# A third state buffer and a rotated order of scan and products in an eight-batch hybrid kernel

## The chip, the cores and the metric

The kernel runs on one core of one Trainium2 chip. The metric is the device time of one execution in microseconds (us). Engines are named as in the profile: PE (TensorE), DVE (VectorE), ACT (ScalarE), POOL (GpSimd), SP (SyncE).

## The reference, cut to what matters

The input is x of 8 batches, 1024 tokens, 128 channels, in float32. Four blocks follow one another, each added to x and each fed with a layer-normalised x: a selective state-space block, a mixture of experts, a token-statistics attention, and the same mixture of experts again. The change touches the first:

```python
delta = softplus(xp[..., :1] * dt_w[:, 0] + dt_b)     # 256 inner channels
dA = exp(delta[..., None] * A)                        # 16 states
dBx = delta[..., None] * Bm[:, :, None, :] * xs[..., None]
def step(h, inp):
    h = dA_t * h + dBx_t
    return h, einsum('bdn,bn->bd', h, C_t)
```

So each of the 8 batches needs, for each of 16 states n, a scan over the 1024 tokens of 256 channels, whose input is delta*xs times a row of B and whose output is multiplied by a row of C and summed over the states. The expert block takes the top 2 of 8 experts with a hidden width of 256; the kernel computes all 8 and weighs them.

## The kernel before

The channels lie on the 128 partitions, in two halves (`DH` = 2), and the 1024 tokens along the free axis in two halves of 512 (`TH` = 2). The kernel is software-pipelined over steps i = 0 to 10. In step i batch i goes through its 16 states, batch i+1 is prepared ("prep": normalise, convolution, delta, B and C), batch i-1 gets its first expert block (h items, experts in the A slots), batch i-2 its attention (m items), and batch i-3 its second expert block (experts in the B slots). `has(i, k)` says whether batch i-k exists. A step has eight slots, B0 to B3 and A0 to A3, of two states each, and every engine has its own hand-written order in them. Steps 8 to 10 have no states. Steps 3 to 6 have all the work.

For state n (running number j = 16 b + n) DVE executes:

- `times_b`: `hs = du * B`, two instructions, one for each token half. B comes from a PSUM bank that PE fills by a matmul (`spread`, L1270) which copies one row over all partitions.
- `scan`: two scans (L908) over `hs` with the decay `dA`, which ACT makes (`decay`, L561).
- `times_c`: `hs = hs * C`, two instructions, C again from such a bank.

Then POOL issues an accumulating DMA of 1 MB that adds `hs` to `ypost` (`sum_states`, L444). The adds of a batch follow one another (`hc_added`). There are two state buffers, so `times_b` of j waits for the add of j-2 (L893). There are three PSUM banks for the spreads; a use u of them waits until use u-3 was read. PE issues one spread in each of the eight units of a slot, one use ahead, between expert matmuls (two `expert_in` in units 0 to 3, one `expert_out` in units 4 to 7). At a new step it issues uses 0 and 1 of the batch together, and both wait until every use of the batch before was read.

ACT does in each slot eight gelus (L605, each frees an expert bank), then loads another table and does `weigh_expert` 0, a decay, `weigh_expert` 1 and 2, a decay, and `weigh_expert` 3 (L597), with prep and attention items between. POOL's order in a slot is: add of state 2s, expert adds 0 and 1, (delta adds), add of state 2s+1, expert adds 2 and 3, (delta adds).

delta = relu + log(1+e) + (e - ((1+e)-1)), with e = exp(-|raw|), is put together by three accumulating DMAs of 1 MB (`add_delta`, L435). In slot A1 ACT makes e (`prep_soft`, L534) and then its logarithm (L536). The first add (A1, first half) takes the logarithm, the second (A1, second half) takes e, the third (A2, first half) takes minus ((1+e)-1), which DVE (`prep_one`, L882, between the two states of A2) and ACT (`sign_rest`, L541) make. `prep_du` (L886, in A3) and the first decay of the next batch (in A3 on ACT, ahead of `weigh_expert` 1) wait for all three.

In B0 DVE has for the batch before: `gate_y` (L928), `residual` 0 (L937) after `prep_norm`, and, at the start of B1, `residual` 1. PE's `project` 1 (L1282) lies between the two residuals: it uses the PSUM bank that `residual` 0 empties, and fills it for `residual` 1.

Of the kernel before, what the change touches and what calls it, by code (L numbers as in the profile page):

```python
# [29 lines left out]
P = 128  # L30
# [8 lines left out]
def hybrid_kernel(nc, x, ln_g, ln_b, in_w, conv_w, conv_b, xproj_w, dt_w, dt_b, A_log, D, out_w,  # L39
# [20 lines left out]
    with ctx:  # L60
# [36 lines left out]
        du = [sb(f"du{i}", [P, DH, T]) for i in range(2)]  # L97
# [6 lines left out]
        hs = [sb(f"hs{i}", [P, DH, T]) for i in range(2)]  # L104
# [17 lines left out]
        wch = sb("wch", [P, T])  # L122
        wsq = sb("wsq", [P, T])
# [116 lines left out]
        BC_USES = 2 * TH * NS  # L240
# [27 lines left out]
        assert NS == 2 * len(SLOTS)  # L268

# [131 lines left out]
        def _(pool):  # L401
# [35 lines left out]
            def sum_states(b, q, n):  # L437

                if n == 0:
                    pool.wait_ge(yinit, b + 1)  # L440
                pool.wait_ge(bc_free, 1 + BC_USES * b + 2 * TH * (n + 1))
                if NS * b + n > 0:
                    pool.wait_ge(hc_added, 16 * (NS * b + n))
                nc.gpsimd.dma_start(ypost[q][:, :, :], hs[n % 2][:, :, :], accum_op=ALU.add).then_inc(hc_added, 16)  # L444
# [12 lines left out]
            def step(q, i):  # L457
                for s, slot in enumerate(SLOTS):
                    mslot = attention_slot(i, s)
                    f, g, experts = slot_group(i, slot)  # L460
                    for j in range(2):
# [7 lines left out]
                        if slot == "A2" and j == 0 and has(i, -1):  # L469
                            add_delta(i + 1, 1 - q, 2)  # L470
# [5 lines left out]
        def _(act):  # L476
# [55 lines left out]
            def prep_soft(b, q):  # L532
                act.wait_ge(prep_free, 1 + PREP_USES * (b - 1) + P_Z)
                nc.scalar.activation(soft[:, :, :], soft[:, :, :], ACT.Exp, scale=-1.0).then_inc(m_act, 1)  # L534
                act.wait_ge(m_act, b + 1)
                nc.scalar.activation(du[q][:, :, :], soft[:, :, :], ACT.Ln, bias=1.0).then_inc(soft_ready, 1)  # L536

            def sign_rest(b, q):

                act.wait_ge(soft_one, b)  # L540
                nc.scalar.activation(du[q][:, :, :], du[q][:, :, :], ACT.Copy, scale=-1.0).then_inc(rest_signed, 1)  # L541
# [8 lines left out]
            def decay(b, q, n):  # L550
# [7 lines left out]
                ahead = 2 if q == 0 and n < 2 else 3  # L558
                if j >= ahead:
                    act.wait_ge(scanned, j - (ahead - 1))  # L560
                nc.scalar.activation(dA[(n + q) % 3][:, :, :], delta[q][:, :, :], ACT.Exp,  # L561
# [90 lines left out]
            def head_softplus(th):  # L652
# [12 lines left out]
                logd = nc.scalar.activation(du[0][:, :, cols], soft[:, :, cols], ACT.Ln, bias=1.0)  # L665
# [47 lines left out]
            def step(q, i):  # L713
                h, m, p = has(i, 1), has(i, 2), has(i, -1)
                for s, slot in enumerate(SLOTS):
# [53 lines left out]
                    for n in (2 * s + 2, 2 * s + 3):  # L769
# [39 lines left out]
        def _(dve):  # L809
# [16 lines left out]
            def newton(step, r, q, t):  # L826

                step(nc.vector.tensor_tensor(t, r, r, ALU.mult))
                step(nc.vector.tensor_tensor(t, t, q, ALU.mult))
                step(nc.vector.tensor_scalar(t, t, -0.5, 1.5, ALU.mult, ALU.add))  # L830
                step(nc.vector.tensor_tensor(r, r, t, ALU.mult))

            def stats(step, src, stat, mu, var, t):
# [4 lines left out]
                nc.vector.tensor_tensor(mu, stat[:, :, 1], stat[:, :, 4], ALU.add)  # L838
                step(nc.vector.tensor_tensor(t, stat[:, :, 1], stat[:, :, 4], ALU.subtract))
                nc.vector.tensor_tensor(var, stat[:, :, 2], stat[:, :, 5], ALU.add)  # L840
                step(nc.vector.tensor_tensor(t, t, t, ALU.mult))
                nc.vector.tensor_scalar(mu, mu, 0.5, None, ALU.mult)
# [36 lines left out]
            def prep_one(b, q):  # L879

                dve.wait_ge(delta_added, 16 * (3 * (b - 1) + 1))
                nc.vector.tensor_scalar(du[q][:, :, :], soft[:, :, :], 1.0, -1.0, ALU.add, ALU.add).then_inc(soft_one, 1)  # L882
# [588 lines left out]
```

## Time and profile before

| | |
|---|---|
| median of 3 runs | 1926.06 us (1924.34 to 1926.14) |
| profiled execution | 1925.91 us, its span 1924.2 us |
| DVE busy | 1551.8 us (81%) |
| PE busy | 1545.9 us (80%) |
| ACT busy | 1295.3 us (67%) |
| granted PE clock, mean | 0.881 |
| first and last scan start | 64.1 and 1655.6 us |

The span is the time from the first to the last instruction in the profile. Busy shares are means over stages that differ, so the stage has to be read before a share means anything. Idle time of an engine counts only where that engine is what the others wait for.

### The profile page before, as it was taken

To read this page: it belongs to the slowest core of one execution; us is meant where nothing else is said; L and a number is where in the kernel's file an instruction comes from. 1 tells how busy PE (TensorE), PEld (TensorE's weight loads), DVE (VectorE), ACT (ScalarE), POOL (GpSimd) and SP (SyncE) were. 2 spreads that over 40 slices of the span, in tenths; PEclk is the share of its full clock that TensorE was granted. 3 is DMA by queue.
4 is the path that set the end of the run, shared out by engine and by line. 5 is a ranking of instruction groups with operands and counts; after the bars stand their busy time and mean duration, and the time that the engine had idled before them with its cause. 6 is when DMAs were issued, how large, how long until landed. Compare 5 with 4: busy or idle time off the path is not lost. (4 is left out here: it accounts for less than half of the span.)

```text
span 1924.2 us, 21299 instructions
## 1 busy us (share of the span) xinstructions
PE 1545.9 (80%) x7346; PEld 989.4 (51%) x7346; DVE 1551.8 (81%) x2280; ACT 1295.3 (67%) x2333; POOL 349.1 (18%) x420
## 2 busy tenths in 40 slices
PE   6364257856687899889988899879998887999998
PEld 2121033533265655556554656556565655677776
DVE  3999899889998979899898989898898999623130
ACT  3434425772487668776877768776878776776866
POOL 0001000220022112211222221212212221222222
PEclk9576567976798899899998999899998999999999
DMA  3356545784478667776778667966777776643334
GB/s 90 66 119 139 116 101 106 150 168 88 90 143 167 124 121 145 151 143 126 153 147 165 118 126 146 175 126 127 145 150 143 148 153 127 127 77 66 66 72 83
DMA packets 86698, 240.06 MB, mean 125 GB/s; under 512 B 7565, under 2 KB 34240, under 8 KB 67520
## 3 DMA queue, kind: packets, MB, share of 16 engines
q0 software_dynamic: 58320, 223.37, 61.1%
q1 hardware_dynamic: 28272, 15.34, 2.7%
q8 instruction: 59, 0.97, 0.2%
q14 instruction: 47, 0.39, 0.1%
HBM read 11.14 MB, written 4.19 MB: 8 GB/s over the span
## 5 line engine op out<-in xcount | busy, mean ns | idle before, releaser
L908 DVE TENSOR_TENSOR_SCAN hs<-dA,hs 128x1024 f32<-128x1024 f32 x256 | 572.5, 2278 | 4.2 <-ACT dA L561 1.2
L1310 PE MATMUL ffn_bank<-fnT,w1s 128*128 128x512 f32 x928 | 501.3, 661 | 74.4 <-ACT wout_tmp L597 44.0
L1322 PEld LDWEIGHTS ffn_bank<-w2s,hid 128*128 128x128 f32 x3328 | 418.1, 198 | 31.0 <-issue 22.0
L1322 PE MATMUL ffn_bank<-w2s,hid 128*128 128x128 f32 x3328 | 417.8, 281 | 0.0
L1270 PE MATMUL bc_bank<-bcs,sel 96*128 96x512 bf16 x512 | 224.4, 445 | 238.2 <-DVE hs L919 184.0
L605 ACT ACTIVATE hid<-ffn_bank 128x512 f32<-128x512 f32 x464 | 266.0, 598 | 145.3 <-PE ffn_bank L1310 144.3
L898 DVE TENSOR_TENSOR hs<-du,bc_bank 128x1024 f32<-128x1024 f32 x256 | 301.4, 1214 | 72.5 <-DMA ypost<-hs 48.2
L455 POOL DMA_DIRECT2D xres<-wout_tmp x256 | 240.6, 996 | 606.7 <-ACT wout_tmp L597 557.5
L1310 PEld LDWEIGHTS ffn_bank<-fnT,w1s 128*128 128x128 f32 x928 | 186.4, 210 | 291.0 <-issue 147.2
L919 DVE TENSOR_TENSOR hs<-hs,bc_bank 128x1024 f32<-128x1024 f32 x256 | 301.9, 1218 | 19.5 <-PE bc_bank L1270 15.7
L597 ACT ACTIVATE wout_tmp<-ffn_bank,wt 128x128 f32<-128x128 f32 x832 | 235.1, 382 | 88.6 <-PE ffn_bank L1322 86.3
L444 POOL DMA_DIRECT2D ypost<-hs x128 | 116.8, 913 | 907.1 <-DVE hs L919 751.0
L561 ACT ACTIVATE dA<-delta,Aneg 128x2048 f32<-128x2048 f32 x128 | 256.6, 2012 | 18.2 <-DVE hs L908 13.4
L1270 PEld LDWEIGHTS bc_bank<-bcs,sel 96*128 96x128 bf16 x512 | 53.9, 106 | 371.1 <-DVE hs L919 199.9
L1238 PE MATMUL prep_bank<-xnT,tapw 128*128 128x512 f32 x224 | 118.2, 676 | 0.0
L627 ACT ACT_TABLE_LOAD x75 | 96.2, 1283 | 2.1 <-PEq L1461 0.8
L1322 PE MATMUL bc_bank<-w2s,hid 128*128 128x128 f32 x768 | 89.8, 275 | 0.0
L497 ACT ACTIVATE ypost<-prep_bank,cols 128x512 f32<-128x512 f32 x28 | 19.2, 687 | 104.5 <-PE prep_bank L1238 104.4
L1322 PEld LDWEIGHTS bc_bank<-w2s,hid 128*128 128x128 f32 x768 | 87.7, 192 | 0.0
L726 ACT ACT_TABLE_LOAD x64 | 82.1, 1283 | 1.1
L597 ACT ACTIVATE wout_tmp<-bc_bank,wt 128x128 f32<-128x128 f32 x192 | 54.9, 368 | 38.6 <-PE bc_bank L1322 37.9
L1238 PEld LDWEIGHTS prep_bank<-xnT,tapw 128*128 128x128 f32 x224 | 49.1, 223 | 55.7 <-issue 54.8
(190 smaller groups left out, 1388.3 us busy)
## 6 DMA issues: line engine op xcount, KB each, us to landing
ypost<-hs POOLq DMA_DIRECT2D x128, 1024.0 KB, 7.3
xres<-wout_tmp POOLq DMA_DIRECT2D x256, 256.0 KB, 5.7
delta<-du POOLq DMA_DIRECT2D x14, 1024.0 KB, 7.8
delta<-soft POOLq DMA_DIRECT2D x7, 1024.0 KB, 12.7
piX<-in_x SPq DMA_DIRECT2D x8, 512.0 KB, 6.1
xres<-in_x SPq DMA_DIRECT2D x8, 512.0 KB, 6.0
out<-xres SPq DMA_DIRECT2D x8, 512.0 KB, 3.2
w1s<-in_w SPq DMA_DIRECT2D x1, 1024.0 KB, 6.7
```

The source lines that it names most:

```text
L444: nc.gpsimd.dma_start(ypost[q][:, :, :], hs[n % 2][:, :, :], accum_op=ALU.add).then_inc(hc_added, 16)
L455: nc.gpsimd.dma_start(xb[:, half(th), :], wout_tmp[v][:, :, :], accum_op=ALU.add).then_inc(xr_added[th], 16)
L561: nc.scalar.activation(dA[(n + q) % 3][:, :, :], delta[q][:, :, :], ACT.Exp, scale=Aneg[:, n:n + 1]).then_inc(dA_ready, 1)
L597: last = nc.scalar.activation(wout_tmp[v][:, tb, :], ffn_bank[bank][:, tb * C:(tb + 1) * C], ACT.Copy, scale=wt[f][:, th * QB + tb, e:e + 1])
L605: nc.scalar.activation(hid[:, u // FC, u % FC, :], ffn_bank[bank][:, :], ACT.Gelu).then_inc(ffn_free[bank], 1)
L898: nc.vector.tensor_tensor(hs[n % 2][:, :, cols], du[q][:, :, cols], bc_bank[u % 3][:, :].unsqueeze(1).to_broadcast([P, DH, BANK]), ALU.mul ...
L908: last = nc.vector.tensor_tensor_scan(h[:, dh, :], dA[(n + q) % 3][:, dh, :], h[:, dh, :], 0.0, ALU.mult, ALU.add)
L919: nc.vector.tensor_tensor(h[:, :, cols], h[:, :, cols], bc_bank[u % 3][:, :].unsqueeze(1).to_broadcast([P, DH, BANK]), ALU.mult).then_inc( ...
L1238: last = nc.tensor.matmul(prep_bank[:, :], tapw[:, tap, dh * P:(dh + 1) * P], xnT[:, th * BANK + tap:th * BANK + tap + BANK], start=(tap = ...
L1270: nc.tensor.matmul(bc_bank[u % 3][:, :], sel[:, j:j + 1].to_broadcast([3 * NBC, P]), bcs[:, q, th * BANK:(th + 1) * BANK], start=True, sto ...
L1310: nc.tensor.matmul(ffn_bank[bank][:, :], w1s[:, e, fc * P:(fc + 1) * P], fnT[f][:, th * BANK:(th + 1) * BANK], start=True, stop=True).then ...
L1322: last = nc.tensor.matmul(ffn_bank[bank][:, tb * C:(tb + 1) * C], hid[:, v, fc, tb * P:(tb + 1) * P], w2s[:, e, fc, :], start=(fc == 0), s ...
```

## The change

There are three state buffers instead of two. To make room there is one `du` instead of two, and the intermediate of delta moves to `aux`, which shares its place with the attention's `wch` and `wsq`. On DVE the order around a state becomes scan n, `times_b` of n+1, `times_c` of n. The uses of the three PSUM banks are numbered through the whole kernel in that order. DVE's other items are put where as many spreads have been consumed as before. For `delta` the first add now takes e and the second the logarithm; the logarithm is made later on ACT, and the third add is issued half a slot later. `newton` has three instructions instead of four and `stats` one fewer.

```diff
-        du = [sb(f"du{i}", [P, DH, T]) for i in range(2)]
+        du = sb("du", [P, DH, T])
-        hs = [sb(f"hs{i}", [P, DH, T]) for i in range(2)]
+        hs = [sb(f"hs{i}", [P, DH, T]) for i in range(3)]
+        aux = sb("aux", [P, 2, T])
+        wch, wsq = aux[:, 0, :], aux[:, 1, :]
+        def b_use(j, th):
+            return th if j == 0 else 2 * TH * j - TH + th
+        def c_use(j, th):
+            return 2 * TH * j + (2 * TH if j < NS * NB - 1 else TH) + th
...
             def add_delta(b, q, part):
-                if part == 0:
-                    pool.wait_ge(soft_ready, b + 1)
-                else:
+                if part > 0:
                     pool.wait_ge(delta_added, 16 * (3 * (b - 1) + part))
-                if part == 2:
-                    pool.wait_ge(rest_signed, b)
-                src = soft if part == 1 else du[q]
+                pool.wait_ge((m_act, soft_ready, rest_signed)[part], b if part == 2 else b + 1)
+                src = soft if part == 0 else aux
...
-                        if slot == "A2" and j == 0 and has(i, -1):
+                        if slot == "A2" and j == 1 and has(i, -1):
                             add_delta(i + 1, 1 - q, 2)
...
+            def prep_log(b, i):
                 act.wait_ge(m_act, b + 1)
-                nc.scalar.activation(du[q][:, :, :], soft[:, :, :], ACT.Ln, bias=1.0).then_inc(soft_ready, 1)
+                if has(i, 2):
+                    act.wait_ge(side_full, side_use(i, S_AOUT[TH - 1]) + 1)
+                nc.scalar.activation(aux[:, :, :], soft[:, :, :], ACT.Ln, bias=1.0).then_inc(soft_ready, 1)
...
-                        if slot == "A2" and n % 2 == 0 and p:
+                        if slot == "A2" and n % 2 == 1 and p:
                             sign_rest(i + 1, 1 - q)
                     if experts:
                         weigh_expert(i, f, g, 3)
+                    if slot == "A1" and p:
+                        prep_log(i + 1, i)
...
             def newton(step, r, q, t):
                 step(nc.vector.tensor_tensor(t, r, r, ALU.mult))
-                step(nc.vector.tensor_tensor(t, t, q, ALU.mult))
-                step(nc.vector.tensor_scalar(t, t, -0.5, 1.5, ALU.mult, ALU.add))
-                step(nc.vector.tensor_tensor(r, r, t, ALU.mult))
+                step(nc.vector.scalar_tensor_tensor(out=t, in0=t, scalar=-0.5, in1=q, op0=ALU.mult, op1=ALU.mult))
+                step(nc.vector.scalar_tensor_tensor(out=r, in0=t, scalar=1.5, in1=r, op0=ALU.add, op1=ALU.mult))
...
             def times_b(b, q, n):
-                if j >= 2:
-                    dve.wait_ge(hc_added, (j - 1) * 16)
+                if j >= 3:
+                    dve.wait_ge(hc_added, (j - 2) * 16)
...
+                def opening(i, s):
+                    slot, mslot = SLOTS[s], attention_slot(i, s)
+                    if slot == "B0" and has(i, -1):
+                        prep_stats(m_step, i + 1)
+                    if mslot == "B3" and has(i, 2):
+                        for th in range(TH):
+                            dve.wait_ge(xr_added[th], adds_done(i - 1, 0, GROUPS - 1, GE - TH + th))
+                        norm_stats(a_step, xres[(i - 2) % 3])
+                    if slot == "A0" and has(i, -1):
+                        prep_rest(i + 1, (i + 1) % 2, 0)
+                    if slot == "B1" and has(i, 1):
+                        residual(i, 1)
...
                     state(scan, n0)
-                    if slot == "B0" and h:
-                        gate_y(i, q1)
-                    state(times_c, n0)
+                    state(times_b, n0 + 1)
-                    if slot == "A2" and p:
-                        prep_one(i + 1, q1)
-                    state(times_b, n1)
+                    state(times_c, n0)
+                    if slot == "B0" and h:
+                        gate_y(i, q1)
...
                     state(scan, n1)
                     if slot == "B0" and p:
                         prep_norm(m_step, i + 1, q1)
-                    if slot == "B0" and h:
-                        residual(i, 0)
+                    if slot == "A2" and p:
+                        prep_one(i + 1, q1)
...
-                    state(times_c, n1)
+                    state(times_b, n1 + 1)
+                    if slot == "B0" and h:
+                        residual(i, 0)
...
+                    if s + 1 < len(SLOTS):
+                        opening(i, s + 1)
+                    elif i + 1 < NB + 3:
+                        opening(i + 1, 0)
+                    state(times_c, n1)
...
-            def spread(b, q, n, k):
+            def spread(u):
-                pe.wait_ge(bc_free, 1 + BC_USES * b + max(u - 2, 0))
+                pe.wait_ge(bc_free, 1 + max(u - 2, 0))
...
-                        ahead = 8 * s + unit + AHEAD
+                        ahead = 8 * len(SLOTS) * i + 8 * s + unit + AHEAD
```

## Rows read from the trace of the kernel before

**Rows 1.** Stretches: length, busy PE, PEld, DVE, ACT, POOL, clock, DMA share, GB/s.

```profile
61.70:226.00 164.30, 78.43 (x136) 24.01 (x136) 156.53 (x129) 76.64 (x70) 16.41 (x19) 0.62 0.58 119
...
1047.00:1259.00 212.00, 184.85 (x916) 120.89 (x916) 192.51 (x283) 160.27 (x291) 43.75 (x51) 0.93 0.73 142
...
1662.00:1924.00 262.00, 252.19 (x1515) 188.30 (x1513) 59.42 (x246) 187.72 (x454) 55.56 (x66) 0.99 0.43 77
```

**Rows 2.** Waits of DVE from 61 to 1662 us: total us, times, longest.

```profile
DVE hs L898 <- DMA ypost<-hs: 48.2, 14, 5.6
DVE hs L898 <- PE bc_bank L1270: 24.0, 14, 4.0
DVE hs L919 <- PE bc_bank L1270: 15.7, 10, 2.2
```

**Rows 3.** Timeline of DVE in step 0: start, length, instruction.

```profile
64.11 4.47 DVE L908 TENSOR_TENSOR_SCAN hs<-dA,hs 128x1024 f32<-128x1024 f32 x2
68.62 2.35 DVE L919 TENSOR_TENSOR hs<-hs,bc_bank 128x1024 f32<-128x1024 f32 x2
70.89 2.35 DVE L898 TENSOR_TENSOR hs<-du,bc_bank 128x1024 f32<-128x1024 f32 x2
73.27 4.47 DVE L908 TENSOR_TENSOR_SCAN hs<-dA,hs 128x1024 f32<-128x1024 f32 x2
77.67 0.15 DVE L828 TENSOR_TENSOR mt<-mr 128x16 f32<-128x16 f32 x1
```

**Rows 4.** Groups of instructions on DVE: one of the four instructions of `newton`.

```profile
L830 DVE TENSOR_SCALAR ft<-ft 128x8 f32<-128x8 f32 x24 | 4.1, 172 | 0.8
```

**Rows 5.** Timeline of DVE, slot A3 of step 5 to step 6.

```profile
1242.21 1.22 DVE L919 TENSOR_TENSOR hs<-hs,bc_bank 128x1024 f32<-128x1024 f32 x1 [0.77 <-PE bc_bank L1270]
...
1247.51 2.35 DVE L898 TENSOR_TENSOR hs<-du,bc_bank 128x1024 f32<-128x1024 f32 x2 [2.90 <-DMA ypost<-hs]
...
1264.26 4.47 DVE L908 TENSOR_TENSOR_SCAN hs<-dA,hs 128x1024 f32<-128x1024 f32 x2
```

**Rows 6.** Timeline of PE in the same stretch: uses 59 and 61, step boundary.

```profile
1237.66 4.08 PE L1310 MATMUL ffn_bank<-fnT,w1s 128*128 128x512 f32 x4 [2.51 <-ACT wout_tmp L597]
1241.54 0.63 PE L1270 MATMUL bc_bank<-bcs,sel 96*128 96x512 bf16 x1
...
1246.39 0.38 PE L1270 MATMUL bc_bank<-bcs,sel 96*128 96x512 bf16 x1
...
1259.08 1.01 PE L1270 MATMUL bc_bank<-bcs,sel 96*128 96x512 bf16 x2 [4.73 <-DVE hs L919]
```

**Rows 7.** Timeline of ACT in the same stretch.

```profile
1236.42 1.19 ACT L597 ACTIVATE wout_tmp<-ffn_bank,wt 128x128 f32<-128x128 f32 x4
...
1249.70 2.01 ACT L561 ACTIVATE dA<-delta,Aneg 128x2048 f32<-128x2048 f32 x1
...
1259.39 3.19 ACT L580 ACTIVATE xres<-xres,xscale 128x128 f32<-128x128 f32 x8
```

**Rows 8.** Timeline of DVE, slots B0 and B1 of step 5.

```profile
1052.77 4.47 DVE L908 TENSOR_TENSOR_SCAN hs<-dA,hs 128x1024 f32<-128x1024 f32 x2
...
1076.13 0.69 DVE L937 TENSOR_TENSOR xres<-xres,side_bank 128x512 f32<-128x512 f32 x1 [1.34 <-PE side_bank L1282]
...
1081.73 4.47 DVE L908 TENSOR_TENSOR_SCAN hs<-dA,hs 128x1024 f32<-128x1024 f32 x2
```

**Rows 9.** Timeline of PE: `project` 1 of step 5.

```profile
1072.55 3.48 PE L1282 MATMUL side_bank<-outw,ypost 128*128 128x128 f32 x16 [1.89 <-DVE xres L937]
```

**Rows 10.** DMA from issue to landing, us: state adds, second delta add, all delta adds.

```profile
ypost<-hs POOLq DMA_DIRECT2D x128, 1024.0 KB, 7.3
...
delta<-soft POOLq DMA_DIRECT2D x7, 1024.0 KB, 12.7
...
DMA to landing us min/median/max: 7.0/8.2/14.1
```

**Rows 11.** Waits of PE in step 5: the attention's normalised tile.

```profile
PE side_bank L1290 <- DVE fn L949: 0.6, 1, 0.6
```

More of the change, by code:

```diff
@@ L239, in hybrid_kernel @@
         N_LOADS = 16
[L240 removed]
+        SPREADS = 2 * TH * NS * NB
         P_CONV = TH
@@ L556, in decay @@
                 j = NS * b + n
[L558 to L561, printed above, removed]
+                if j >= 3:
+                    act.wait_ge(scanned, j - 2)
+                nc.scalar.activation(dA[j % 3][:, :, :], delta[q][:, :, :], ACT.Exp,
                                      scale=Aneg[:, n:n + 1]).then_inc(dA_ready, 1)
@@ L1061, in head_delta @@
                 cols = slice(th * BANK, (th + 1) * BANK)
-                d, e, s = delta[0][:, :, cols], soft[:, :, cols], du[0][:, :, cols]
+                d, e, s = delta[0][:, :, cols], soft[:, :, cols], aux[:, :, cols]
                 if th == 0:
@@ L1075, in head_delta @@
                 dve.wait_ge(delta_ready, th + 1)
-                last = nc.vector.tensor_tensor(du[0][:, :, cols], d, ypost[0][:, :, cols], ALU.mult)
+                last = nc.vector.tensor_tensor(du[:, :, cols], d, ypost[0][:, :, cols], ALU.mult)
                 if th == TH - 1:
@@ L1094, in _ @@
             head_delta(1, head_split)
+            times_b(0, 0, 0)
             def step(q, i):
@@ L1102, in state @@
                 def state(part, n):
-                    if has(i, 0):
+                    if has(i, 0) and n < NS:
                         part(i, q, n)
+                    if has(i, 0) and n == NS and p:
+                        part(i + 1, q1, 0)
+                def opening(i, s):
[10 more added lines that the diff above has]
+                        residual(i, 1)
                 for s, slot in enumerate(SLOTS):
@@ L1108, in step @@
                     n0, n1 = 2 * s, 2 * s + 1
-                    if slot == "B0" and p:
-                        prep_stats(m_step, i + 1)
-                    if mslot == "B3" and m:
-                        for th in range(TH):
-                            dve.wait_ge(xr_added[th], adds_done(i - 1, 0, GROUPS - 1, GE - TH + th))
-                        norm_stats(a_step, xm)
-                    if slot == "A0" and p:
-                        prep_rest(i + 1, q1, 0)
-                    if slot == "B1" and h:
-                        residual(i, 1)
-                    state(times_b, n0)
+                    if (i, s) == (0, 0):
+                        opening(0, 0)
                     if mslot == "A2" and m:
@@ L1435, in step @@
                     for unit in range(8):
-                        ahead = 8 * s + unit + AHEAD
-                        uses = range(AHEAD + 1) if ahead == AHEAD else range(ahead, min(ahead + 1, BC_USES))
-                        if has(i, 0):
-                            for use in uses:
-                                spread(i, q, use // (2 * TH), use % (2 * TH))
+                        ahead = 8 * len(SLOTS) * i + 8 * s + unit + AHEAD
+                        first = 0 if ahead == AHEAD else ahead
+                        for use in range(first, min(ahead + 1, SPREADS)):
+                            spread(use)
                         if experts and unit < 4:
```

63 lines of the change are left out of this document (34 added, 29 removed).

## The prediction

> **What bounds the kernel now.** I read the stretches of busy time first, then DVE's waits, then the timelines of DVE, PE and ACT over one full step. States run up to about 1662 us. In step 0 DVE is busy 156.5 of 164.3 us and PE half of that: DVE alone sets the pace. In step 5 DVE is busy 192.5 of 212 us, PE 184.9, ACT 160.3: three engines near full, so each wait has to be placed. Behind the states PE is busy 252 of 262 us and nothing here touches its work [rows 1].
>
> DVE waits for two things at its states: for the add that frees a state buffer, 48.2 us, and for spreads, 24.0 and 15.7 us [rows 2]. The first is what the change removes by name. The question is what is late next.
>
> The timelines of step 5 answer it. Between the first normalised tile for the expert block (slot B2) and the end of A3, PE hardly waits for DVE. Its only wait there that I count is 0.6 us for the attention's tile [rows 11]. It runs in a loop with ACT: experts fill banks, gelus and `weigh_expert` empty them. In A3 PE waits 2.51 us for the last `weigh_expert` of A2 and only then, at 1241.54, gets to spread use 59, and at 1246.39 to use 61 [rows 6]. DVE took use 59 at 1242.21, after a wait of 0.77 for PE, and two instructions later stood 2.90 us for a state add [rows 5]. So the add's wait in A3 runs beside PE's and ACT's own lateness. Take it away and DVE meets the spread's wait. From the step boundary to B1 it is the reverse: PE waits 4.73 us at the boundary [rows 6] and 1.89 for the residual [rows 9]; DVE leads there.
>
> **The change part by part.**
>
> *Order of the state.* Before, a product that needs the scan starts 0.04 us after the scan's end (64.11 + 4.47 = 68.58, then 68.62) and a scan starts 0.03 after its product (70.89 + 2.35 = 73.24, then 73.27). An instruction that needs nothing of the one before starts 0.08 before its end (68.62 + 2.35 = 70.97, then 70.89) or 0.07 (73.27 + 4.47 = 77.74, then 77.67) [rows 3]. The new order has no dependent neighbours in a state: 0.11 us less for each such pair, at most two in a state. Counted in the order of the code, other items already stand between in 4 of step 0's 32 pairs and in 14 of 32 in a full step, so 28 and 18 pairs are left. Lengths between starts in what follows: scan 4.39, product 2.27.
>
> The Trainium skill ("VectorE: DVE Perf Modes", section on the DRAIN you can't avoid) says that the next operation does not start until the pipe is empty, and that a semaphore between them costs nothing extra. By it the new order gives nothing of its own; the four gaps above say 0.11 us.
>
> *Smaller chains.* One instruction of `newton` lasts 0.17 us [rows 4] and with its wait about 0.21 us from start to start; two instructions become one and two become one, and with one fewer in `stats` I take 0.5 us for a normalisation (0.42 + 0.08). A full step has four.
>
> *The third buffer.* `times_b` of j now waits for the add of j-3, issued a scan, two products and a scan earlier: 4.39 + 2.27 + 2.27 + 4.39 = 13.3 us and more, against 9.2 before. An add lands in 7.3 us alone [rows 10], but one behind another took 12.7 [rows 10], still inside. So I expect the 48.2 us of these waits to go.
>
> *What that is worth in step 0.* There DVE is alone on the path: 5.6 us of add wait (the longest of all, in its last state [rows 2]), 28 pairs by 0.11 = 3.1, 0.5 for the normalisation. Against it: the logarithm's add is now the second and `prep_one` waits for it. By 7.3 us for the first and 5.4 for each next in the queue (my estimate from 7.3 alone and 12.7 for a second one behind it [rows 10]) it lands 1.2 us late. Step 0: 5.6 + 3.1 + 0.5 - 1.2 = 8.0 us.
>
> *What it is worth at the end of a full step.* I let PE and ACT stand and put DVE on their times. Use 61 is ready at 1246.39 + 0.38 = 1246.8 [rows 6]. Then comes that half of `times_c` of state 14 (1.2), scan 15 (4.39), `prep_du` (2.3), `times_b` of the next state (2.27), `prep_stats` (2.9), `times_c` of 15 (2.27): the next batch's first scan starts at 1262.1 instead of 1264.26 [rows 5]. The gain is 2.1, rounded to 2.0, not 5.7 of add waits: the rest becomes waits for uses 57, 59 and 61.
>
> *The step boundary on PE.* The numbering through the kernel takes PE's 4.73 us wait away [rows 6]. I cost that at nothing: ACT is busy without a gap up to the end of `scale_x` at 1262.6 [rows 7], so no gelu frees a bank before, and PE would fill three banks and stand. If ACT were not late there, it could be up to 4.7.
>
> *The residuals, a loss.* Before, scan 0 to scan 2 took 1081.73 - 1052.77 = 28.96 us, `times_c` of state 1 stood between the residuals and DVE still waited 1.34 for `project` 1 [rows 8]. Now residual 0 and residual 1 are neighbours, and the whole `project` (3.48 us at the clock it had [rows 9], about 3.6 with its hand-over) is a wait. Summed up: scan 4.39, b 2.27, c 2.27, `gate_y` 2.25, scan 4.39, `prep_norm` 2.86, b 2.27, residual 0.71, wait 3.6, residual 0.73, c 2.27, `norm_stats` 2.53 = 30.5. So 1.6 us are lost here in each of steps 1 to 7. In steps whose `project` ran at full clock both sides shrink alike.
>
> *Rest of a step.* Slot B1 gives back 0.4 (two pairs, part of a shorter `newton`) before PE enters B2, and the attention's tile comes earlier by the 0.5 that PE waited [rows 11]. In B2 to A0 PE sets the pace and faster DVE is worth nothing.
>
> *The moved logarithm and third add.* ACT does the same work; `weigh_expert` 1 to 3 in A1 come 1.8 us sooner, but the gelus behind them do not. The third add is issued in POOL's order behind `weigh_expert` 3, which ends at 1236.42 + 1.19 = 1237.6. Before it in the queue stand the add of state 13 and two expert adds; by the rates above it lands near 1248.2. The first decay of the next batch, which waits for it with `weigh_expert` 1 to 3 behind it on ACT, starts at 1249.70 [rows 7]. Hidden, by 1.5 us. I take nothing, and keep the other end below.
>
> **Sum.** Step 0: 8.0. Steps 1 and 2, where DVE leads in all of B: 2.0 - 1.6 + 1.4 (eight more pairs and a normalisation) = 1.8 each, 3.6. Steps 3 to 6: 2.0 - 1.6 + 0.4 + 0.5 = 1.3 each, 5.2. Step 7 has no preparation and DVE leads throughout: 19 pairs outside B0 give 2.1, three normalisations 1.5, part of its spread waits 1.0 (an estimate), residuals -1.6: 3.0. The tail: 0. Together 19.8 us. The profiled execution took 1925.9 (1.7 outside its span), the median is 1926.1, so one sum does for both: 1906 us.
>
> **The rivals.**
>
> *DVE is the bound all along.* Its busy time is the highest of all engines in step 5. Then all counts: add waits 48.2, 162 pairs by 0.11 = 17.8, 27 normalisations by 0.5 = 13.5, less seven residuals 11.2 and 1.2: 67 us, 1859. Against it: uses 59 and 61 come late for a reason DVE has no part in [rows 6].
>
> *Slower: the third delta add is late.* Place: the next batch's first decay on ACT in A3, with PE and ACT the tight loop. There are 1249.7 - 1237.9 = 11.8 us for it. Delta adds landed in 7.0 to 14.1 us [rows 10]. At 14.1 it costs 2.3 us in each of 7 batches, 16 us, and gives 1922. From 11.8 + 19.8/7 = 14.6 us it eats the whole gain; at 16.5 us, if it shares the queue with state 14 as well, 4.7 x 7 = 33 and 1939.
>
> *The order gives nothing of its own.* The 0.11 may belong to kinds of instruction, not to dependence. Then 3.1 in step 0, about 1 in each of steps 1 and 2, 0.5 in each of 3 to 6 and 2.1 in step 7 fall away, 9 us: 1915. The start at 77.67 right behind a scan speaks against it [rows 3]. This is what the DRAIN rule of the Trainium skill would make.
>
> *The change does not show.* If each steady step loses in B0 what it wins in A3 and `prep_one` waits more in step 0, the sum is near 3 us: within 0.2%.
>
> **How the numbers follow.** Forecast 0.64, DVE bound 0.10, late add 0.12, order worth nothing 0.08, no change 0.06. About 0.2% (4 us) is what a measurement of this kernel can tell from no change. Faster by more: 0.64 + 0.10 + 0.08 = 0.82, same 0.06, slower 0.12. The forecast's own range is 1890 to 1920: steady steps between -1 and +4 us each, the boundary's 4.7 partly won. To leave out 2 in 10, I go from 1881 (half of the way to the DVE-bound case) to 1922 (the late add at the slowest landing seen).
>
> **What the profile after would show.** The waits of `times_b` for `ypost` near zero; waits of DVE for spreads clearly above 40 us, most of them in A3; the wait of L937 near 2 to 4 us in each of seven steps, against 1 now; step 0 about 8 us shorter, full steps about 1 us; no dependent gap of 0.04 behind a scan; ACT's decay without a wait for the delta adds. If full steps shorten by 5 us or more, the fixed loop of PE and ACT is the wrong step of mine; if ACT waits for delta, the late add is it.

## The result: 1908.2 us, 0.84% faster

The changed kernel took 1908.18 us (median of 4 runs, 1906.98 to 1909.95), the kernel before, measured beside it, 1925.2 us. The ratio is 0.9916, 95% interval 0.9899 to 0.9934. Measured once more, later, it took 1909.63 us, ratio 0.9908 (0.9895 to 0.9921). The experiments were run in three groups on three chips, each with the kernel before beside them. Times of different groups are compared by their ratio to it; a ratio difference of 0.001 is 1.9 us.

The page of the profile after (span 1907.5 us, granted clock 0.900 against 0.881), then its stretches that answer to [rows 1]:

```profile
PE 1525.2 (80%) x7346; PEld 978.1 (51%) x7346; DVE 1529.3 (80%) x2216; ACT 1292.8 (68%) x2333; POOL 350.9 (18%) x420
```

```profile
61.00:219.00 158.00, 77.06 (x136) 23.11 (x136) 156.09 (x147) 78.67 (x72) 15.48 (x18) 0.63 0.60 123
1036.00:1248.00 212.00, 183.31 (x916) 120.59 (x916) 189.74 (x274) 160.22 (x292) 44.02 (x51) 0.95 0.73 142
```

DVE is still busy for nearly all of step 0 and three engines are near full in step 5.

DVE's waits of after from 61 to 1650 us (total, times, longest) answer to [rows 2]:

```profile
DVE hs L930 <- PE bc_bank L1298: 42.2, 37, 2.5
DVE hs L908 <- PE bc_bank L1298: 30.8, 13, 4.0
DVE xres L948 <- PE side_bank L1310: 25.7, 7, 4.0
```

The 48.2 us for state adds are gone: no wait for `ypost` is left. The waits for spreads rose from 39.7 to 73.0 us, and the one for the second residual from 5.4 us (5 times) to 25.7 us (once in each of steps 1 to 7). So the waits that went came back under other names, 33 us for spreads and 20 for the residual. Nearly all of the rise for spreads lies at the end of a step: from scan 12 of a batch to the first scan of the next these waits were 7.5 us before and are 36.8 after, over steps 0 to 6. In B2 and B3 they were there before (28.4 us) and stayed (27.0).

Where in time the 17 us came, from first scan of one batch to first scan of the next (step 7: to its last scan), out of the timeline of DVE, with PE's busy time in each stretch:

| step | before, us | after, us | difference | predicted | PE busy before | PE busy after |
|---|---|---|---|---|---|---|
| 0 | 165.07 | 155.83 | -9.2 | -8.0 | 78.43 | 75.00 |
| 1 | 192.69 | 189.76 | -2.9 | -1.8 | 131.89 | 128.26 |
| 2 | 205.64 | 204.10 | -1.5 | -1.8 | 146.98 | 143.96 |
| 3 | 215.41 | 211.45 | -4.0 | -1.3 | 189.05 | 183.96 |
| 4 | 209.85 | 211.58 | +1.7 | -1.3 | 184.50 | 183.29 |
| 5 | 211.49 | 211.62 | +0.1 | -1.3 | 184.87 | 183.31 |
| 6 | 211.86 | 208.69 | -3.2 | -1.3 | 185.23 | 183.32 |
| 7 | 177.27 | 179.26 | +2.0 | -3.0 | 150.81 | 147.33 |

With 0.4 us less ahead of the first scan and 0.7 more behind the last that is 16.7 us, the difference of the spans. Step 0 did what was said. The full steps (3 to 6) give 5.3 in sum (5.2 was said), but not evenly, and step 7 lost where it should have gained.

B0 and B1 of step 5 after, DVE's timeline (start, length, instruction, wait ahead of it), answer to [rows 8]:

```profile
1036.46 4.47 DVE L918 TENSOR_TENSOR_SCAN hs<-dA,hs 128x1024 f32<-128x1024 f32 x2
1040.85 2.32 DVE L908 TENSOR_TENSOR hs<-du,bc_bank 128x1024 f32<-128x1024 f32 x2
...
1045.14 1.22 DVE L930 TENSOR_TENSOR hs<-hs,bc_bank 128x1024 f32<-128x1024 f32 x1 [0.65 <-PE bc_bank L1298]
...
1058.13 0.69 DVE L948 TENSOR_TENSOR xres<-xres,side_bank 128x512 f32<-128x512 f32 x1
1062.72 0.69 DVE L948 TENSOR_TENSOR xres<-xres,side_bank 128x512 f32<-128x512 f32 x1 [3.90 <-PE side_bank L1310]
...
1068.24 2.29 DVE L918 TENSOR_TENSOR_SCAN hs<-dA,hs 128x1024 f32<-128x1024 f32 x1
```

The product behind a scan starts 0.08 us before the scan's end (1036.46 + 4.47 = 1040.93), where the dependent one of before started 0.04 behind it [rows 3]. Scan 0 to scan 2 takes 31.78 us, where the prediction had 30.5 and the kernel before took 28.96: the whole of `project` 1 is a wait of 3.90.

A3 and the boundary of the same step, DVE first, then PE; they answer to [rows 5] and [rows 6]:

```profile
1228.11 1.22 DVE L908 TENSOR_TENSOR hs<-du,bc_bank 128x1024 f32<-128x1024 f32 x1 [1.97 <-PE bc_bank L1298]
...
1230.95 1.22 DVE L930 TENSOR_TENSOR hs<-hs,bc_bank 128x1024 f32<-128x1024 f32 x1 [0.45 <-PE bc_bank L1298]
1232.79 1.22 DVE L930 TENSOR_TENSOR hs<-hs,bc_bank 128x1024 f32<-128x1024 f32 x1 [0.62 <-PE bc_bank L1298]
...
1248.08 4.47 DVE L918 TENSOR_TENSOR_SCAN hs<-dA,hs 128x1024 f32<-128x1024 f32 x2
```

```profile
1223.56 4.08 PE L1338 MATMUL ffn_bank<-fnT,w1s 128*128 128x512 f32 x4 [3.38 <-ACT wout_tmp L607]
1227.44 0.63 PE L1298 MATMUL bc_bank<-bcs,sel 96*128 96x512 bf16 x1
...
1230.43 0.38 PE L1298 MATMUL bc_bank<-bcs,sel 96*128 96x512 bf16 x1
...
1249.82 1.03 PE L1338 MATMUL ffn_bank<-fnT,w1s 128*128 128x512 f32 x1 [4.75 <-ACT hid L615]
```

PE still waits for `weigh_expert`, and the spreads behind that wait come when they come; DVE now stands for them at 1228.11, 1230.95 and 1232.79. At the boundary PE's wait for DVE (4.73 us before) has become one of 4.75 us for a gelu: it filled its banks and stood, as the prediction had it.

The decay that was to wait for the third delta add: one wait in the whole run, in step 0, off the path (DVE waits for no decay there).

```profile
ACT dA L571 <- DMA delta<-aux: 9.6, 1, 9.6
```

### The profile page after: what moved, and what is told of

Its sections match the earlier page's. It is cut to its first block, busy times and chain, and to the rows that moved or that the text cites. A ratio compares the mean times of both kernels' runs of the same rounds, so it can differ in the third digit from the quotient of the medians.

```text
span 1907.5 us, 21246 instructions
## 1 busy us (share of the span) xinstructions
PE 1525.2 (80%) x7346; PEld 978.1 (51%) x7346; DVE 1529.3 (80%) x2216; ACT 1292.8 (68%) x2333; POOL 350.9 (18%) x420
## 4 chain that ended last, share of the span: by engine, by line
PE 42%; DVE 24%; ACT 19%; issue 10%; DMA 5%; POOL 0%; ACTq 0%; POOLq 0%; DVEq 0%
PE ffn_bank L1338 15%; DVE hs L918 9%; PE ffn_bank L1350 7%; ACT wout_tmp L607 6%; DVE hs L908 5%; PE bc_bank L1350 4%; DVE hs L930 4%; PE prep_bank L1261 3%; ACT dA L571 3%; PE bc_bank L1298 2%; DMA ypost<-hs 2%; ACT L736 2%; PE bc_bank L1338 2%; PE side_bank L1310 1%; PE prep_bank L1278 1%
## 5 line engine op out<-in xcount | busy, mean ns | idle before, releaser
L1338 PE MATMUL ffn_bank<-fnT,w1s 128*128 128x512 f32 x928 | 492.0, 649 | 104.2 <-ACT hid L615 63.8
L1350 PEld LDWEIGHTS ffn_bank<-w2s,hid 128*128 128x128 f32 x3328 | 408.6, 194 | 32.2 <-issue 23.6
L1350 PE MATMUL ffn_bank<-w2s,hid 128*128 128x128 f32 x3328 | 409.1, 276 | 0.0
L1298 PE MATMUL bc_bank<-bcs,sel 96*128 96x512 bf16 x512 | 218.3, 429 | 192.6 <-DVE hs L908 145.1
L908 DVE TENSOR_TENSOR hs<-du,bc_bank 128x1024 f32<-128x1024 f32 x256 | 300.1, 1210 | 31.8 <-PE bc_bank L1298 30.8
L450 POOL DMA_DIRECT2D ypost<-hs x128 | 111.9, 874 | 1084.1 <-DVE hs L930 1069.9
L571 ACT ACTIVATE dA<-delta,Aneg 128x2048 f32<-128x2048 f32 x128 | 256.9, 2016 | 17.7 <-DMA delta<-aux 9.6
L503 ACT ACTIVATE ypost<-prep_bank,cols 128x512 f32<-128x512 f32 x28 | 19.2, 687 | 102.2 <-PE prep_bank L1261 102.2
```

The source lines that it names most:

```text
L571: nc.scalar.activation(dA[j % 3][:, :, :], delta[q][:, :, :], ACT.Exp, scale=Aneg[:, n:n + 1]).then_inc(dA_ready, 1)
L908: nc.vector.tensor_tensor(hs[j % 3][:, :, cols], du[:, :, cols], bc_bank[u % 3][:, :].unsqueeze(1).to_broadcast([P, DH, BANK]), ALU.mult). ...
L1298: nc.tensor.matmul(bc_bank[u % 3][:, :], sel[:, row:row + 1].to_broadcast([3 * NBC, P]), bcs[:, b % 2, th * BANK:(th + 1) * BANK], start=T ...
L1338: nc.tensor.matmul(ffn_bank[bank][:, :], w1s[:, e, fc * P:(fc + 1) * P], fnT[f][:, th * BANK:(th + 1) * BANK], start=True, stop=True).then ...
L1350: last = nc.tensor.matmul(ffn_bank[bank][:, tb * C:(tb + 1) * C], hid[:, v, fc, tb * P:(tb + 1) * P], w2s[:, e, fc, :], start=(fc == 0), s ...
```

## The experiments

All ratios are to the kernel before, run beside the kernel on the same chip. "Both" is the third buffer with the shorter normalisation. The last column is the ratio less one, times 1926 us.

| kernel | us | ratio, 95% | against before, us |
|---|---|---|---|
| changed | 1908.2 | 0.9916 (0.9899, 0.9934) | -16.2 |
| changed, again | 1909.6 | 0.9908 (0.9895, 0.9921) | -17.7 |
| third buffer alone | 1905.9 | 0.9906 (0.9891, 0.9922) | -18.1 |
| shorter normalisation alone | 1918.5 | 0.9968 (0.9954, 0.9982) | -6.2 |
| both of these | 1899.7 | 0.9862 (0.9844, 0.9879) | -26.6 |
| both, numbering through the kernel | 1905.4 | 0.9889 (0.9875, 0.9904) | -21.4 |
| both, residuals together | 1924.9 | 0.9984 (0.9976, 0.9993) | -3.1 |
| changed, residual 1 behind `times_c` | 1915.5 | 0.9952 (0.9933, 0.9970) | -9.2 |
| changed, residuals two products apart | 1897.6 | 0.9860 (0.9843, 0.9876) | -27.0 |
| the same, boundary wait back | 1893.6 | 0.9825 (0.9812, 0.9838) | -33.7 |
| changed, boundary wait back | 1908.8 | 0.9909 (0.9895, 0.9924) | -17.5 |
| changed, `scale_x` of one block | 1904.8 | 0.9884 (0.9868, 0.9901) | -22.3 |

**Third buffer alone.** The kernel before, its order and numbering kept, with three state buffers, one `du`, `aux`, and the logarithm and the third delta add moved as in the change.

```diff
-        hs = [sb(f"hs{i}", [P, DH, T]) for i in range(2)]
+        hs = [sb(f"hs{i}", [P, DH, T]) for i in range(3)]
...
-                if j >= 2:
-                    dve.wait_ge(hc_added, (j - 1) * 16)
+                if j >= 3:
+                    dve.wait_ge(hc_added, (j - 2) * 16)
```

> The kernel before in its old order of scan, C, B and its old newton and stats, with three state buffers, one du, aux, and the moved logarithm and third delta add. Account of the prediction: add waits 0 instead of 48, the wait turns into spread waits in A3; 4.4 us in step 0 and 2.0 at each of six step ends, 16 us, time near 1909. Rival 1 (VectorE is the bound all along): the full 48 us, 1877. Rival 2 (the buffer is worth something only with the new order): within 4 us of before.

It gave 18 to 19.5 us where 16 was said; step 0 went from 165.07 to 159.21 us (5.9; the working gives 5.6 - 1.2 = 4.4, and the late logarithm caused no wait of DVE in this step; in the changed kernel it caused one of 0.5 us). In its DVE waits from 61 to 1650 us the ones for spreads make 70.5, hardly less than in the changed kernel:

```profile
DVE hs L901 <- PE bc_bank L1273: 41.2, 35, 4.0
DVE hs L922 <- PE bc_bank L1273: 29.3, 13, 4.7
```

So the add waits turn into spread waits with the third buffer alone; the new order has no part in that.

**The shorter normalisation alone**, on the kernel before:

```diff
-                step(nc.vector.tensor_tensor(t, t, q, ALU.mult))
-                step(nc.vector.tensor_scalar(t, t, -0.5, 1.5, ALU.mult, ALU.add))
-                step(nc.vector.tensor_tensor(r, r, t, ALU.mult))
+                step(nc.vector.scalar_tensor_tensor(out=t, in0=t, scalar=-0.5, in1=q, op0=ALU.mult, op1=ALU.mult))
+                step(nc.vector.scalar_tensor_tensor(out=r, in0=t, scalar=1.5, in1=r, op0=ALU.add, op1=ALU.mult))
```

> The kernel before with only the shorter newton and stats. Account of the prediction: 27 normalisations beside states save 0.5 us each, but only those in step 0, in B0, B1 and ahead of A0, and in steps 1, 2 and 7 are on the path: 8 to 9 us, time near 1916. Rival 1 (VectorE bound all along): 13.5 us, 1912. Rival 2 (off the path): within 3 us of before.

6.2 by the ratio, 7.0 by the medians; about half of 27 normalisations at 0.5 us shows.

**Both together**, all of the change but the rotated order with its placements and the numbering:

> The kernel before in its old order with the third buffer, the moved logarithm and third add, and the shorter newton and stats: everything of the change but the rotated order with its new places for VectorE's items and the numbering of the spreads. If the parts add up (20 us and 7 us measured apart): 1898, and then the rotated order costs about 10 us in the changed kernel. Rival (the rotated order gives what the account says, 9 us, and loses 11 at the residuals): 1905 to 1910, as the changed kernel.

The parts add up to within the intervals: 18.1 + 6.2 = 24.3 against 26.6. So everything else in the change together costs about 10 us.

**Numbering through the kernel**, added to that:

```diff
-                    dve.wait_ge(bc_full, BC_USES * b + u + 1)
+                    dve.wait_ge(bc_full, u + 1)
...
-                pe.wait_ge(bc_free, 1 + BC_USES * b + max(u - 2, 0))
+                pe.wait_ge(bc_free, 1 + max(u - 2, 0))
```

> As the kernel with third buffer and newton in the old order, and the spreads' uses are numbered through the kernel, so that TensorE's first spread of a step waits for the use three back, not for the whole batch. Account of the prediction: nothing at the boundary, within 2 us of the kernel without it. Rival (TensorE's boundary wait counts once the add waits are gone): 3 us or more in each full step, 1875 to 1885.

By the ratios it costs 5 us, where nothing was expected; the two intervals just touch (from 0.9875 and up to 0.9879). The profiled executions are further apart than the medians, 11.4 us against 5.8. Of that, 2.4 us lie ahead of the first scan, where the edit changes nothing, and 3.3 in step 3, with the same matmuls at a slower clock. They differ most in step 7, 182.06 against 174.92 us. There DVE's first scan starts at 1453.80, without this edit at 1449.04. PE's timeline around it, with the edit and then without:

```profile
1452.37 0.38 PE L1271 MATMUL bc_bank<-bcs,sel 96*128 96x512 bf16 x1
1452.59 1.02 PE L1311 MATMUL ffn_bank<-fnT,w1s 128*128 128x512 f32 x2
1458.23 2.03 PE L1311 MATMUL ffn_bank<-fnT,w1s 128*128 128x512 f32 x2 [4.61 <-ACT hid L606]
1460.05 0.63 PE L1271 MATMUL bc_bank<-bcs,sel 96*128 96x512 bf16 x1
```

```profile
1445.96 1.01 PE L1271 MATMUL bc_bank<-bcs,sel 96*128 96x512 bf16 x2 [2.90 <-DVE hs L920]
...
1452.55 1.13 PE L1311 MATMUL ffn_bank<-fnT,w1s 128*128 128x512 f32 x2 [1.60 <-ACT hid L606]
1453.51 0.38 PE L1271 MATMUL bc_bank<-bcs,sel 96*128 96x512 bf16 x1
```

The wait isn't saved, it moves behind the matmuls of the expert block, and the spread that is queued behind them comes 6.25 us after DVE's first scan instead of 4.47. `project` for the first half starts 17.0 us after that scan (at 1470.77) instead of 14.4 us (at 1463.39). Not all of this is the queue: the gelu that ends PE's wait came 4.4 instead of 3.5 us after the scan, and the matmuls behind the one long wait of 4.61 us ran slower (two in 2.03 us instead of 1.13). In step 7 DVE leads, so it pays: from scan 0 to scan 2 it took 28.33 us instead of 25.72, 2.6 more.

The other 4.5 us of step 7 come behind scan 8, and most of them behind scan 12, where the edit changes nothing. Scan 12 to scan 14 of this step, with the edit and without, then the same stretch in the pair of kernels with the residuals two products apart (below), without and with the boundary wait:

```profile
1600.16:1624.12 23.96, 19.24 (x107) 15.27 (x105) 21.03 (x27) 15.71 (x33) 5.13 (x6) 0.86 0.63 120
1592.11:1613.47 21.36, 17.08 (x109) 12.87 (x107) 20.85 (x26) 15.77 (x34) 5.13 (x6) 1.00 0.63 119
1591.74:1612.69 20.95, 16.99 (x108) 12.78 (x107) 20.54 (x26) 15.71 (x33) 4.78 (x7) 1.00 0.77 145
1588.19:1612.09 23.90, 19.33 (x107) 15.36 (x105) 20.72 (x27) 15.82 (x33) 5.57 (x7) 0.86 0.73 137
```

The slow stretch goes with the granted clock (0.86 against 1.00, third number from the right), and not with the numbering: in the second pair it is the kernel with the old wait that has it. So the trace shows 2.6 us as the cost of the numbering; whether the rest of the 5 us follows from it stays open.

**The boundary wait put back in the changed kernel:**

```diff
+                        if unit == 0 and s == 0 and i > 0:
+                            if ahead < SPREADS:
+                                pe.wait_ge(bc_free, 1 + ahead - 1)
+                            first = ahead - 1
+                        if unit == 7 and s == len(SLOTS) - 1:
+                            first = ahead + 1
```

> The changed kernel, but at each new step TensorE issues the first spread of the new step only together with the second and waits for all uses but the last two consumed, much as before. Account of the prediction: the 4.7 us of TensorE's boundary wait are worth nothing, since ScalarE's gelus are late there; time 1906 to 1910. Rival (TensorE is the pace at the boundary): 3 to 4.7 us in each of 7 steps, 1930 to 1940.

Nothing: 0.9909 against 0.9916 and 0.9908.

**The boundary's own cause: ACT is late there.** `scale_x` scales one of eight token blocks, so the residual input of the other seven is left unscaled:

> The changed kernel, with ScalarE's scale_x done for one of its eight token blocks only (seven eighths of the residual are left unscaled), which takes 2.8 us of ScalarE's work away between A3 and B0. If the loop of TensorE and ScalarE closes over the step boundary, TensorE's experts of B0 start 2.8 us sooner and full steps shorten by 2 to 2.8 us: 1890 to 1896. Rival (VectorE sets the pace from the boundary to B1): at most 4 us in all, 1904 or more.

2.8 us of ACT's time less in each step gave 4 to 6 us in all (1904.8 against 1908.8 us for the row above it in the table, run beside it). The full steps changed by +1.1, -1.0, +1.1 and -1.1 us: ACT's lateness at the boundary alone does not hold the loop. All of the gain is in step 7, 175.63 against 179.26 us, and there between scan 0 and scan 2 (26.29 against 30.16). Where DVE leads, ACT's lateness costs.

**Residual 1 behind `times_c`** in the changed kernel, so that `project` 1 has a product to hide behind:

```diff
-                    if slot == "B1" and has(i, 1):
-                        residual(i, 1)
...
                     if slot == "B1" and h:
+                        residual(i, 1)
                         norm_stats(h_step, xh)
```

> The changed kernel with one item of VectorE moved: residual 1 goes from just ahead of times_c of state 1 to just behind it, so the product covers project 1. Account of the prediction (VectorE leads from the step boundary to B1): the waits of residual 1 fall from 25.7 us in all to under 12, full steps get about 2.0 us shorter, seven steps make 13 to 14 us, time near 1895. Rival (the loop of TensorE and ScalarE alone fixes a full step): the wait moves to the next spread, full steps stay at 211.6 us, time 1905 to 1908.

The time is neither: it is 7 to 8 us slower than the changed kernel (seven of eight runs took 1914.6 to 1918.7 us, one 1903.4). The residual's wait is gone, and the waits for spreads grew from 73.0 to 108.9 us, by more than the 25.7 that went:

```profile
DVE hs L930 <- PE bc_bank L1297: 75.9, 54, 4.1
DVE hs L908 <- PE bc_bank L1297: 33.0, 14, 5.2
```

Step 5 shows where the wait went, DVE first, then PE:

```profile
1066.18 0.68 DVE L948 TENSOR_TENSOR xres<-xres,side_bank 128x512 f32<-128x512 f32 x1
1066.89 1.22 DVE L930 TENSOR_TENSOR hs<-hs,bc_bank 128x1024 f32<-128x1024 f32 x1
1070.35 1.22 DVE L930 TENSOR_TENSOR hs<-hs,bc_bank 128x1024 f32<-128x1024 f32 x1 [2.24 <-PE bc_bank L1297]
```

```profile
1067.00 2.89 PE L1309 MATMUL side_bank<-outw,ypost 128*128 128x128 f32 x16 [4.26 <-DVE xres L948]
1069.68 0.63 PE L1297 MATMUL bc_bank<-bcs,sel 96*128 96x512 bf16 x1
```

The second half of `times_c` needs a spread that PE issues behind `project` 1. So the product that was to cover `project` 1 waits for it all the same, and only its first half is cover. From scan 0 to scan 2 steps 1 to 7 got 2.9 us shorter together, not 13. Full steps stayed at 211.6 us (steps 4 and 5: 211.64 and 211.66), as the rival had it. The profile is 9.4 us longer over the eight steps than that of the changed kernel, 7.9 of it in step 1, where a second profile of the changed kernel is itself 6.8 us longer than its first. In step 5 the same 916 matmuls took 186.6 us of PE instead of 183.3, at a granted clock of 0.93 instead of 0.95. Why the time is longer, and not the same, is not shown beyond that.

**Both residuals apart.** As above, and residual 0 moved from behind `times_b` to ahead of it:

```diff
+                    if slot == "B0" and h:
+                        residual(i, 0)
                     state(times_b, n1 + 1)
-                    if slot == "B0" and h:
-                        residual(i, 0)
```

> As the kernel with residual 1 behind times_c, and residual 0 also goes back to just behind prep_norm, ahead of times_b of state 2, so two products cover project 1 and TensorE gets its bank 2.3 us sooner. Account of the prediction: first scan to third scan of a full step 26.9 us instead of 30.5, residual waits near 0, full steps 3.5 us shorter, step 7 less, time near 1885. Rival (fixed loop of TensorE and ScalarE): 1903 to 1908.

10.8 us better than the changed kernel by the first ratio, 9.3 by the second; 23 were said by the account and 0 to 5 by the rival, so both were wrong. Close to the 11.2 us that the prediction charged the residuals with, but not for its reason. From scan 0 to scan 2 steps 1 to 7 took 197.9 us together instead of 219.0, 21 less. Half of that was given back: B2 and B3 of the full steps (scan 4 to scan 8) took 222.7 us instead of 215.1, and DVE's waits for PE in them grew from 25.5 to 33.0.

**The same with the boundary wait back:**

> The changed kernel with both residuals apart (as measured at 1897.6 us) and TensorE's boundary wait put back (worth 0.6 us in the changed kernel). If the through numbering is worth nothing either way in the rotated order: 1896 to 1899. Rival (as in the old order, where the numbering cost 6 us): near 1892. Against the old order with third buffer and newton (1899.7) this prices the rotated order at an equal boundary; the account of the prediction says 3 us of it in step 0, and nothing in full steps.

1893.6 us, ratio 0.9825: the fastest of all, 34 us under the kernel before and 16 under the changed one, which ran beside it (1909.6). The intervals of this kernel (up to 0.9838) and of the one without the wait (from 0.9843) do not meet: by the ratios the numbering cost 6 to 7 us here, on two different chips. Where, the profiles don't tell: those two executions took 1896.7 and 1897.2 us, and step 7 is longer with the wait (180.55) than without it (175.88), most of it in the stretch at the lower clock shown above. Against the old order (0.9862) the rotated one is 7 us faster. That is not the order alone: here two products stand between the residuals and there one, and DVE's wait for them is 4.0 us against 11.3.

**Residuals together in the old order**, residual 1 right behind residual 0, on top of both parts:

```diff
-                    if slot == "B1" and h:
-                        residual(i, 1)
                     state(times_b, n0)
...
                     if slot == "B0" and h:
                         residual(i, 0)
+                        residual(i, 1)
```

> The kernel with third buffer and newton in the old order (1899.7 us), with one thing changed: residual 1 follows residual 0 at once, ahead of times_c of state 1, so the whole of project 1 is a wait of VectorE, as in the changed kernel. Account of the prediction: residual waits rise from 4.6 us to about 26, 1.6 to 2.2 us lost in each of seven steps, 1911 to 1915. Rival (hidden behind the loop of TensorE and ScalarE): under 4 us, 1900 to 1903.

It loses 23.5 us by the ratios, where 11 to 15 were said. DVE's wait for residuals from 61 to 1650 us, without and with the edit:

```profile
DVE xres L938 <- PE side_bank L1283: 11.3, 6, 3.8
```

```profile
DVE xres L938 <- PE side_bank L1282: 22.3, 8, 4.0
```

The wait grew by 11.0 us, not by 21 as was said, and the time by twice that. Of the 22.8 us that the eight steps grew by, 19.2 lie between scan 0 and scan 2: 2.3 in each of steps 1 to 6 and 5.4 in step 7. PE's busy time over the eight steps grew by 17.5 (1240.6 to 1258.0) with the same matmuls. So a count of DVE's waits is not the price of a residual; the stretch around it has to be measured.

**The changed kernel once more**, beside the last two:

> The changed kernel itself once more, beside the others of this call, to compare with them directly: 1907 to 1910 by its first runs.

0.9908; two profiles of one kernel have PE busy 1228.4 and 1238.1 us over the eight steps.

**What one kernel shows of the clock.** In the kernel with both parts, steps 3 and 5 last 208.26 and 208.25 us with PE busy 183.42 and 183.40, step 4 lasts 211.60 with 186.75. PE's timeline in step 3 and in step 4, both from 32.89 us behind the step's first scan (611.42 and 819.68):

```profile
644.31 0.61 PE L1271 MATMUL bc_bank<-bcs,sel 96*128 96x512 bf16 x1 [2.81 <-DVE hs L920]
644.71 3.08 PE L1323 MATMUL ffn_bank<-w2s,hid 128*128 128x128 f32 x16
647.63 0.38 PE L1271 MATMUL bc_bank<-bcs,sel 96*128 96x512 bf16 x1
```

```profile
852.57 0.61 PE L1271 MATMUL bc_bank<-bcs,sel 96*128 96x512 bf16 x1 [2.81 <-DVE hs L920]
852.97 3.62 PE L1323 MATMUL ffn_bank<-w2s,hid 128*128 128x128 f32 x16
856.38 0.63 PE L1271 MATMUL bc_bank<-bcs,sel 96*128 96x512 bf16 x1
```

From the step's start up to 852.97 the two agree to 0.02 us, waits included. Then the same 16 matmuls take 3.62 us instead of 3.08, and the spread behind them 0.63 instead of 0.38. By 859.50 step 4 is 1.6 us late. For the next 40 us the two run alike again, at that distance. At 689.52 and 899.39, behind a wait of 0.78 us in both, they part a second time: the same two matmuls take 1.13 us in step 3 and 1.84 in step 4. Windows of 10 us, both from 80.00 us behind the step's first scan, give the granted clock (third number from the right):

```profile
691.42:701.42 10.00, 10.00 (x47) 6.21 (x46) 7.47 (x10) 5.68 (x11) 0.86 (x1) 1.00 0.84 161
899.68:909.68 10.00, 10.00 (x22) 4.12 (x22) 5.70 (x14) 5.03 (x9) 0.84 (x1) 0.83 0.90 172
```

PE is busy throughout both, and in step 4 part of the window is at the lower of the clock's two levels (1.2 instead of 2.4 GHz). The whole step ends 3.3 us later.

## Why the prediction came out as it did

**What held.** The add waits went, all 48.2 us. They turned into waits for spreads at the end of the step, since PE waits there for `weigh_expert` (3.38 us after). Step 0 gave 9.2 for 8.0: the third buffer 5.9 (5.6 - 1.2 said), the normalisation 0.3 (0.5), the order 158.93 - 155.83 = 3.1 (28 pairs by 0.11 = 3.1). The third delta add was hidden, so the rival on the slower side did not come. The boundary wait became a wait for a gelu, and in the changed kernel it is worth nothing.

**DVE as the bound all along** fell: 1859 was 49 us away, and 73 us of spread waits stand in the changed kernel.

**The order gives nothing of its own** fell in step 0, where the order gave 3.1 us. Over the kernel the order has no price of its own: the 7 us between the two best kernels of either order hold the place of the residuals too. The gaps of -0.08 and +0.04 us are those of [rows 3]. The Trainium skill ("VectorE: DVE Perf Modes", section "The DRAIN you can't avoid") also says that a next operation that is not held starts earlier. The trace agrees: the product that needs nothing of the scan starts 0.08 us before the scan's end, 0.12 us earlier than the one that needed it.

**The terms that were mis-sized.** The largest is the residuals: "So 1.6 us are lost here in each of steps 1 to 7", 11.2 in all. From scan 0 to scan 2 steps 1 to 7 took 194.6 us together before and 219.0 after, a loss of 24.4. The 1.6 was worked out in step 5, and step 5 was the exception. Before, the stretch took 28.96 us there and 27.4 in steps 3, 4 and 6, where `project` 1 took 2.02 us; after, it took 31.7 to 31.8 in all four, with `project` 1 at 3.5 to 3.6. That in steps with `project` at full clock "both sides shrink alike" did not hold. `project` 1 of step 6, before and after:

```profile
1283.91 2.02 PE L1282 MATMUL side_bank<-outw,ypost 128*128 128x128 f32 x16 [1.76 <-DVE xres L937]
```

```profile
1270.58 3.62 PE L1310 MATMUL side_bank<-outw,ypost 128*128 128x128 f32 x16 [4.27 <-DVE xres L948]
```

The new order has PE stand longer ahead of it (4.27 instead of 1.76 us), and it then runs slower.

Secondly the numbering: "I cost that at nothing", with up to 4.7 us of gain as the other end. By the ratios it was a loss of 5 us in the old order and of 6 to 7 with the residuals apart, and nothing in the changed kernel. The traces show 2.6 us of it, in one pair only. The argument looked at what PE does during the wait (fill three banks and stand) and stopped there. It left out what is queued behind: spreads and `project`, which DVE waits for wherever it leads.

Thirdly step 7: 3.0 us of gain were said, 2.0 of loss came. From scan 0 to scan 2 it lost 4.8 us (1.6 was said), and the rest of the step gave 2.8 (4.6 was said). In B0 of this step DVE waits 3.6 us for spreads and 2.3 for the residual. Before, it waited for spreads 1.1 us in the whole of the step. The prediction gave step 7 a shorter spread wait by 1.0. Each of two edits takes back about as much as the other: the residuals apart 3.4 us (175.88), ACT earlier at the boundary 3.6 (175.63). Putting the boundary wait back gave 0.7 us, so the numbering explains little of it in this kernel.

**The full steps are right only in sum.** 5.3 us came, of which 4.0 in step 3 alone, where the kernel before had PE busy 4 us longer than in its other full steps. Steps 4 to 6 together gave 1.3 where 3.9 was said. By stretches it is two errors that cancel: from scan 0 to scan 2 the four steps lost 15.8 us (6.4 was said), and all the rest of them gave 21.1 (11.6 was said), 11.0 of it from scan 12 on (8.0 was said). PE was busy 743.7 us in the four before and 733.9 after: it stood 4.5 us longer in them than before, and was busy 9.8 us less. The account by waits would have PE stand less. So how much of the 5.3 is the mechanism and how much the clock is not settled. Over the parts the balance reads: third buffer 18 (16 said before that run), normalisation 6 to 8 (8 to 9 said before that run), order with the residuals together and the numbering a loss of 10 (about 2 by the prediction's own terms: 9 for the order less 11.2). These errors partly cancel, and that the time came within 2 us of the forecast is luck to that extent. What the runs do show is that the third buffer and the shorter normalisation make the gain, and that the placement of the residuals takes about 10 us of it back.

## What to carry to other kernels

When a wait is to be removed, look at what the awaited engine does at that time; if it is late itself, the wait changes its name and little else. Before a producer's wait is dropped as free, follow its queue: run ahead into a full buffer, it stands with work behind it that others need; here that cost 2.6 us in the one step where a trace shows it. A consumer that needs two pieces in a row from one engine should have work between them at least as long as a piece takes to make, and that work must not itself need what is queued behind the piece: one product between the residuals gained nothing, two, with residual 0 earlier, gained 9 to 11 us. And a price that is read in one step has to be compared with the same stretch of its neighbours: the step that was read here was the exception.

## What was not expected of the hardware

The granted clock differs between repeats of the same work within one execution. Steps with the same work take 208.26 or 211.60 us, with PE busy 183.4 or 186.7, and they part at a matmul up to which their timelines agree to 0.02 us from the step's start on. Two profiles of the changed kernel differ by 7 us in one step (step 1: 189.76 and 196.60, PE busy 128.26 and 135.07, clock 0.82 and 0.78). This is as large as most edits here, and in two of them PE's busy time rose: with residual 1 moved PE stood 16 us less over the eight steps and was busy 25 us longer (12 and 16 against the second profile of the changed kernel), and with the residuals together in the old order it was busy 17.5 us longer. What sets the fall off stays open; no run here varied it by itself.
